# Node stage: the residual and norm chain ahead of the score copies, the table stores behind the gelus

## The edit

On VectorE the score copies of block k-3 move behind the chain of block k-2. On ScalarE the wait for the scores and the two table stores of block k-3 move from right behind the table copies to behind the gelus of block k-1. Nothing else changes; no work is added or taken away.

```diff
--- before.py
+++ after.py
@@ -850,15 +850,6 @@
                     V.tensor_tensor(y[:, u], y[:, u], rows["ln1_w"][:], ALU.mult).then_inc(s_y, 1)
                     dve.wait_ge(s_y, 2 * k + 1)
                     V.tensor_tensor(y[:, u], y[:, u], rows["ln1_b"][:], ALU.add).then_inc(s_y, 1)
-                if live(k - 3, NB):
-                    q, v = k - 3, (u - 3) % 2
-                    dve.wait_ge(s_g, q + 1)
-                    if reused(q, 2):
-                        dve.wait_ge(s_tab[v], 16 * (q - v))
-                    for d in range(2):
-                        V.tensor_copy(table[:, v, d, TW + d * H:TW + (d + 1) * H], p_a[:, d * H:(d + 1) * H]).then_inc(s_score, 1)
-                    V.tensor_copy(g["aD"][:, :, bass.ds(q, 1), :],
-                                  p_a[:, 2 * H:4 * H].rearrange("p (d o h) -> p d o h", d=2, o=1)).then_inc(s_score, 1)
                 if live(k - 2, NB):
                     q, w, v = k - 2, (u - 2) % RING, u % 2
                     dve.wait_ge(s_f, q + 1)
@@ -876,6 +867,15 @@
                     if reused(q, 1):
                         dve.wait_ge(s_n3, q)
                     norm(z[:, v], 2, q, s_mv3, s_sd3, own_b, 9)
+                if live(k - 3, NB):
+                    q, v = k - 3, (u - 3) % 2
+                    dve.wait_ge(s_g, q + 1)
+                    if reused(q, 2):
+                        dve.wait_ge(s_tab[v], 16 * (q - v))
+                    for d in range(2):
+                        V.tensor_copy(table[:, v, d, TW + d * H:TW + (d + 1) * H], p_a[:, d * H:(d + 1) * H]).then_inc(s_score, 1)
+                    V.tensor_copy(g["aD"][:, :, bass.ds(q, 1), :],
+                                  p_a[:, 2 * H:4 * H].rearrange("p (d o h) -> p d o h", d=2, o=1)).then_inc(s_score, 1)
             run_steps(dve, NB, RING, 3, step)
 
         @block.scalar
@@ -900,10 +900,6 @@
                     for d in range(2):
                         S.copy(table[:, v, d, 0:TW].rearrange("p (h c) -> p h c", c=HW)[:, :, 0:C],
                                p_g[:, d * H * C:(d + 1) * H * C].rearrange("p (h c) -> p h c", c=C)).then_inc(s_tabled, 1)
-                    act.wait_ge(s_tabled, 2 * q + 2)
-                    act.wait_ge(s_score, 3 * q + 3)
-                    for d in range(2):
-                        act.dma_start(g["gat_rows"][bass.ds(q * P + d * NPAD, P)], table[:, v, d]).then_inc(s_tab[v], 16)
                 if live(k - 2, NB):
                     q, v = k - 2, u % 2
                     act.wait_ge(s_z, q + 1)
@@ -922,6 +918,12 @@
                             act.wait_ge(s_f, q - 1)
                         S.activation(hid[:, v, m * P:(m + 1) * P], p_u[:, m // 4, (m % 4) * P:(m % 4 + 1) * P],
                                      ACT.Gelu, bias=b1[:, m:m + 1]).then_inc(s_hid, 1)
+                if live(k - 3, NB):
+                    q, v = k - 3, (u - 3) % 2
+                    act.wait_ge(s_tabled, 2 * q + 2)
+                    act.wait_ge(s_score, 3 * q + 3)
+                    for d in range(2):
+                        act.dma_start(g["gat_rows"][bass.ds(q * P + d * NPAD, P)], table[:, v, d]).then_inc(s_tab[v], 16)
                 if live(k - 2, NB):
                     q = k - 2
                     act.wait_ge(s_t3, q + 1)
```

## What the kernel has to compute

```python
h = x @ self_W + self_b + agg            # x @ self_W + self_b was stored before; agg lies in SBUF
x1 = layer_norm(x + h, ln1_w, ln1_b)
f = gelu(x1 @ W1 + b1) @ W2 + b2
out = layer_norm(x1 + f, ln2_w, ln2_b)
x = x_in + out                           # "mid_rows"
h = maximum(_layernorm(x), 0.0)          # "n3"
h_gat = einsum('nd,dhc->nhc', h, W)      # p_g, both directions
a_s = sum(h_gat * att_src, -1); a_d = sum(h_gat * att_dst, -1)   # p_a
```

## The kernel as it stood

| what | value |
|---|---|
| time, median of 3 runs | 6227.65 us (6216.39 to 6243.91) |
| the profiled execution: its time, its span | 6223.36 us, 6221.6 us |
| busy over the whole span: TensorE, VectorE, ScalarE | 84%, 67%, 31% |
| transposes of n3 (L967), one set for each of 49 blocks: first and last start | 2223.7 us, 3328.9 us |
| from 2750 to 3000 us, busy: TensorE, VectorE, ScalarE | 226.03, 115.50, 85.59 us |

### Its profile

How to read it: one execution, slowest core, us unless ns; L and a number is a source line. 1 busy time by engine, 2 the same in 40 slices (tenths; PEclk the granted TensorE clock), 3 DMA queues, 4 the chain that set the end, 5 groups by cost and what they waited for, 6 DMA issues and landing times. The chain is left out here.

```text
span 6221.6 us, 105124 instructions
## 1 busy us (share of the span) xinstructions
PE 5219.9 (84%) x23584; PEld 3327.1 (53%) x23585; DVE 4174.4 (67%) x9276; ACT 1938.0 (31%) x6955; POOL 2759.2 (44%) x2845
## 2 busy tenths in 40 slices
PE   7999996999999778889885888887878788878892
PEld 3444443555555355566563666666656666666440
DVE  3776775444444354444445988898989988889558
ACT  6211110000000033333332544444444444445211
POOL 0000007777777500000003777777777777777004
PEclk9999998999999989999997988889899989889996
DMA  3222226777777811111112555455555555557105
GB/s 118 87 87 81 90 80 205 210 210 210 210 210 210 172 48 47 48 48 43 46 44 64 137 136 136 128 134 132 133 134 135 136 135 133 131 130 133 31 0 158
DMA packets 316188, 740.08 MB, mean 119 GB/s; under 512 B 64236, under 2 KB 137964, under 8 KB 309548
## 3 DMA queue, kind: packets, MB, share of 16 engines
q0 software_dynamic: 163168, 497.60, 30.2%
q1 hardware_dynamic: 110444, 136.75, 8.8%
q10 hardware_dynamic: 42336, 103.38, 4.3%
HBM read 631.49 MB, written 105.98 MB: 119 GB/s over the span
## 5 line engine op out<-in xcount | busy, mean ns | idle before, releaser
L1110 POOL DMA_INDIRECT rowsE<-gat_rows,stageE x1856 | 1774.5, 956 | 646.9 <-issue 475.8
L649 POOL DMA_INDIRECT rowsB<-rel_rows,stageB x926 | 904.2, 977 | 1247.3 <-ACT stageB L636 947.2
L728 PE MATMUL p_sumB<-rowsB,hotB 128*128 128x512 f32 x1852 | 1015.8, 637 | 169.8 <-DMA rowsB<-rel_rows,stageB 131.0
L1297 PE MATMUL p_sE<-rowsE,hotE 128*128 128x260 f32 x3712 | 1056.1, 447 | 0.0
L1169 ACT ACTIVATE rowsE<-rowsE,weightE 128x65 f32<-128x65 f32 x3712 | 915.1, 335 | 5.2 <-issue 0.3
L1297 PEld LDWEIGHTS p_sE<-rowsE,hotE 128*128 128x128 f32 x3712 | 802.2, 224 | 164.7 <-issue 12.1
L551 PE MATMUL p_oA<-acc,hTA 128*128 128x512 f32 x1960 | 854.7, 593 | 0.0
L713 DVE TENSOR_TENSOR acc<-acc,p_sumB 128x513 f32 x463 | 319.6, 690 | 668.5 <-PE p_sumB L729 667.5
L551 PEld LDWEIGHTS p_oA<-acc,hTA 128*128 128x128 f32 x1960 | 367.9, 191 | 435.5 <-issue 435.5
L729 PEld LDWEIGHTS p_sumB<-ones,hotB 128*128 128x128 f32 x1852 | 353.9, 191 | 445.9 <-issue 445.9
L1023 POOL MEMSET parts<- 128x2352 bf16 x1 | 2.1, 2057 | 1186.8 <-POOLq L743 1186.8
(11 more groups left out here) (202 smaller groups left out, 6696.9 us busy)
## 6 DMA issues: line engine op xcount, KB each, us to landing
placeE<-local_rows SPq DMA_DIRECT2D x464, 128.0 KB
rel_rows<-acc ACTq DMA_DIRECT2D x49, 1024.0 KB, 3.9
rowsE<-gat_rows,stageE POOLq DMA_INDIRECT x1856
rowsB<-rel_rows,stageB POOLq DMA_INDIRECT x926, 3.7
gat_rows<-tableC ACTq DMA_DIRECT2D x98, 134.0 KB, 2.0
xinA<-in_x SPq DMA_DIRECT2D x49, 256.0 KB, 2.6
base_rows<-acc ACTq DMA_DIRECT2D x49, 256.0 KB, 4.2
xinC<-in_x SPq DMA_DIRECT2D x49, 256.0 KB, 3.5
```

The source lines that it names most:

```text
L649: nc.gpsimd.indirect_dma_start(out=rows[u][j][:], out_offset=None, in_=g["rel_rows"], in_offset=bass.IndirectOffsetOnAxis(ap=stage[:, u, j ...
L728: T.matmul(p_sum[:, v, 0:D], hot[:, v, j], rows[u][j][:], start=(j == 0), stop=(j == SG - 1))
L1110: nc.gpsimd.indirect_dma_start(out=rows[u5][:, t], out_offset=None, in_=g["gat_rows"], in_offset=bass.IndirectOffsetOnAxis(ap=stage[:, u5, ...
L1297: m = T.matmul(p_s[:, i, 0:TW], hot[:, v, i * SG + j], rows[w][:, i * SG + j, 0:TW], start=(j == 0), stop=(j == SG - 1))
```

## Timing with the edit

The edit saved 2.9% of the run time.

| | time, median | range | ratio to before (95% interval) |
|---|---|---|---|
| before | 6232.77 us (4 runs) | 6216.39 to 6243.91 | |
| changed | 6055.45 us (4 runs) | 6039.65 to 6061.89 | 0.9714 (0.9683 to 0.9745) |

The kernel is 177.3 us faster; its profiled execution took 6061.89 us, with a span of 6060.1 us. The forecast had the direction right and the size too small: 6100 us, 6068 to 6140.

What follows compares the result with a forecast made beforehand. TensorE sets the node stage's pace, busy 226.03 us of 250 at clock 0.95. Some 2.2 us from each of 48 steps, about 105 us, plus 20 to 25 us of clock, gave 6100 us, range 6068 to 6140.

Steps and rivals of the forecast that it cites:

- The chain of cause: Node stage: VectorE's residual add queues behind score copies waiting for p_a; the change moves its chain 4.2 us earlier.
- The mechanism: Node stage: relu ends about 2864.2, transposes start 1.66 us earlier, last four gelus bound by the product, copies find p_a ready.
- The table stores: ScalarE, 0.85 us of issue: next ln1 root moves back some 1.1 us; ln1 still ends 0.7 us before p_f.
- The term of the pauses: TensorE, node stage: pauses of 1.68 and 0.59 us; some 2.2 us go from each of 48 steps, about 105 us.
- The term of the clock: Node stage: half-clock stretches cost 1.0 us a step; part of up to 48 us returns, taken as 20 to 25.
- The way to lose: Node stage: denser work lowers the clock; at 0.80 a step takes 24.6 us, kernel about 6300 us; chance of slower 0.03.

## Looking back

### Why the prediction was right in its direction and too small in its size

The forecast was 6100 us, some 128 us less than before: 105 us for two pauses of TensorE in each step and 20 to 25 us of regained clock. The kernel took 6055.5 us, 177.3 us less. The chain of cause was right, and both terms of the sum were too small.

**The cause.** Before the change, VectorE waited for an older block's projection p_a before it began the residual and norm chain of the next block, although the product p_f that the chain needs was complete 4.2 us earlier. TensorE then paused twice a step for the end of that chain (1.7 and 0.6 us), and its granted clock was 0.95 instead of 1.00 because of these pauses. The change lets the chain start at p_f. A step of the node stage went from 23.03 to 19.21 us, 48 of them from 1105 to 922 us, and the kernel from 6232.8 to 6055.5 us. With that one wait put back into the changed kernel, the step was 22.23 us: 3.02 of the 3.82 us hung on it. The other 0.80, by subtraction, is 0.3 us of the copies' own time in front of the chain and 0.5 us of clock, which went with the slightly longer pause.

**The mechanism held.** The forecast had the relu come early enough for TensorE to run from its first MLP product straight into the transposes, the second half of the gelus bound by that product, and the score copies finding p_a ready. The timeline after shows all three. From the start of p_g to the end of the relu it was 13.25 us before and 8.70 after: 4.55 us less, not the 4.2 forecast, as the copies left the chain too. The second half of the gelus waited up to 0.53 us for the product, and TensorE waited for nothing.

**The table stores** behind the gelus were expected to delay the root of the next first norm (ln1) by 1.1 us and to leave that norm 0.7 us of slack. Their issue (0.34 us each) ran beside the last gelus. From the end of the gelus to the root's table load it took 1.20 us (2863.34 to 2864.54), 0.98 before (2871.94 to 2872.92): 0.2 us later, not 1.1. VectorE had 1.4 to 1.6 us to spare before p_f. Put behind the gelus in the kernel before, without the rest, the stores changed nothing measurable (6222.5 against 6221.4 us). The slack was larger than forecast, and the time did not hang on it.

**The term of the pauses was too small: 2.2 us a step forecast, 2.81 measured** (22.02 at full clock to 19.21), 135 us instead of 105. The forecast took its two pauses from the idle times in brackets, 1.68 and 0.59 us. Those are counted from the modelled end of the last matmul, and in an unbroken stream the next matmul starts before that end: after the change the transposes start at 2862.01 while p_u's group is drawn to 2854.78 + 7.39 = 2862.17. Start to start, p_u to the n3 transposes went from 9.13 us (2881.40 to 2890.53) to 7.23, and the y transposes to p_f from 1.19 to 0.44. Besides, behind the pause the first weight load of the n3 transposes starts together with their first matmul, at 2868.51; in the unbroken stream it starts 0.12 us ahead of it, at 2861.89 against 2862.01:

```profile
2868.51 0.42 PEld L967 LDWEIGHTS p_t3C<-ident,n3C 128*128 128x128 f32 x4 [1.87 <-ACT n3C L916]
```

```profile
2861.89 0.47 PEld L969 LDWEIGHTS p_t3C<-ident,n3C 128*128 128x128 f32 x4
```

The first is before the change, the second after it. The n3 transposes went from 0.49 to 0.43 us and p_f from 6.97 to 6.87, start to start. Together 1.90 + 0.75 + 0.06 + 0.10 = 2.81 us, the whole difference between the two steps.

**The term of the clock was too small by half: of up to 48 us only a part was expected back, taken as 20 to 25, with no row to say which part.** All of it came back. With the pauses filled by 8 and 3 spare matmuls in the kernel before, nothing else changed, the granted clock was 1.00, the step 22.02 us, and the kernel 6171.3 against 6219.9 us: 48.5 us for the clock alone. From the first to the last n3 transposes the stage took 1105.2 us before, 1057.0 with the pauses filled and 922.1 after the change, so 135 + 48 = 183 us is its whole gain. With only one of the two terms too small the sum, from 6227.65 us, would have come to 6070 or 6075 us. The way to lose that the forecast named, denser work at a lower clock, did not show: at 250 us busy of 250 the clock was 1.00.

The Trainium skill, "TensorE: Matmul & The Clock Gate", in its section "A second HAM failure mode: psum-queue depth-cycling", tells of a kernel where short idles between groups of matmuls made the clock swing between half and full rate. This trace agrees: pauses of 1.7 and 0.6 us in a step of 22 us went with 1.0 us a step lost to it, and with the pauses filled there was none. The same page of the Trainium skill lists two states of the clock in its section on the HAM clock gate, 1.2 and 2.4 GHz. The longest record of p_f before took 1222 ns against a median of 592, about twice as long, which agrees too.

### What to carry to other kernels

In an engine's program, look at what each wait stands in front of. Here three tiny copies cost little themselves (0.33 us), but their wait for a late product held back a chain that was ready 4.2 us sooner, and the fix was to let the ready work go first. When an engine that sets the pace has pauses in every step, price them from start to start against an unbroken stretch. If its clock is below 1.00 there, the loss of clock may hang on the pauses, as it did here; filling the pauses with spare matmuls of their length shows how much. Moving an issue of DMAs behind activations can be needed for the order of the waits and still be worth nothing by itself.

### What the runs showed of the hardware that was not expected

- The loss of clock comes in whole stretches, not evenly. Two stretches of one average step each, next to each other, of the kernel before (stretch, length, busy time by engine, TensorE clock, DMA share, GB/s):

```profile
2690.60:2713.63 23.03, 20.70 (x108) 14.05 (x107) 11.06 (x28) 7.93 (x18) 0.00 (x0) 1.00 0.15 46
2713.63:2736.66 23.03, 20.55 (x104) 13.81 (x103) 10.94 (x27) 7.93 (x18) 0.00 (x0) 0.93 0.13 46
```

  The time lost shows in p_f, the product behind the second pause:

```profile
2775.21 8.83 PE L982 MATMUL p_fC<-w2C,hidC 128*128 128x512 f32 x16 [0.59 <-ACT hidC L923]
...
2870.19 7.13 PE L982 MATMUL p_fC<-w2C,hidC 128*128 128x512 f32 x16 [0.59 <-ACT hidC L923]
```

  28 of the 48 steps are longer than 23 us, and between the ends of the stage they come in series of four to six. All steps have the two pauses; why some have the stretch and some not, no run here shows.
- A slightly shorter first pause, in the kernel with the wait put back (nearly all 1.33 to 1.65 us instead of 1.55 to 1.90, the second unchanged at 0.6), went with a smaller loss of clock: 0.5 us a step instead of 1.0, with 13 long steps instead of 28. No run varied the pause by itself.
- A 128x128 matmul in float32 is two records in the trace, 0.11 us from one start to the next: 16 filled 3.57 us.
- The attention stage, with the same code, took 2371 to 2416 us in six profiles; the granted clock from its first to its last matmul on gathered rows was 0.90 in the profile before and 0.88 in the one after. In this kernel a change of less than some 20 us is read better from the steps of its own stage.
